# DMA transposes in place of TensorE transposes in an eight-core attention and mixture-of-experts kernel

### Which function is being tuned?

```python
xn  = layernorm(x)                                  # x: 32 x 2048 x 1024, float32
q, k, v = split(xn @ W_qkv.T)
s   = softmax(q @ k.T / 32) @ v @ W_out.T
top2 gates of softmax(xn @ gate_W), normalised -> cw
f   = xn + sum over 8 experts e of cw[:, e] * (relu(xn @ W1[e] + b1[e]) @ W2[e] + b2[e])
out = x + s * silu(f)
```

### What does the change do?

Three turnings move from TensorE to DMA: the gathered tokens of each unit (SP's queue, SBUF to SBUF), the tokens of batches 2 and 3 (SP's queue, straight from `xn_scr`, four pieces of 512 tokens per batch), and the probabilities of batches 2 and 3 (ScalarE's queue, SBUF to SBUF, into two alternating buffers). The TensorE transposes, their PSUM copies, the plain loads of these tokens (`stage_load`, `load_x3`) and the waits that went with them are gone. Batches 0 and 1 stay as they were.

```diff
+        attnT2 = [attnT[:, :].rearrange("p (k q) -> p k q", k=QT),
+                  xntm[:, :, :].rearrange("p n (k q) -> p (n k) q", q=128)]
...
 (GpSimd, tokens)
-                        g.wait_ge(t_ft, n - 3)
+                        g.wait_ge(d_xt[j % 2], 32 * (j // 2))
...
 (SP)
-            for n in range(NST - 4):
-                store_y(n)
+            def unit_features(j):
+                if j == 0:
+                    q.wait_ge(v_d, D_ALL)
+                elif j == 1:
+                    q.wait_ge(v_id, 2)
+                else:
+                    q.wait_ge(t_m1, HIDC * (j - 1))
+                for ti in range(2):
+                    n = 2 * j + ti
+                    q.wait_ge(d_xg[n % 4], 16 * (n // 4 + 1))
+                    q.dma_start_transpose(xT[j % 2][:, :, ti * 128:(ti + 1) * 128],
+                                          xg[n % 4]).then_inc(d_xt[j % 2], 16)
+            def batch_features(b):
+                for k in range(4):
+                    q.dma_start_transpose(xf[b][:, :, k * 512:(k + 1) * 512],
+                                          xn_d[b * S + k * 512:b * S + (k + 1) * 512, :]).then_inc(d_xf[k], 16)
+            unit_features(0)
+            unit_features(1)
+            for j in range(NU - 2):
+                store_y(2 * j)
+                store_y(2 * j + 1)
+                unit_features(j + 2)
             q.wait_ge(t_m1, HIDC * (NU - 1))
-            q.wait_ge(t_ft, NST)
-            (four stage_load of the tokens of batch 2)
...
+            store_y(NST - 4)
+            store_y(NST - 3)
+            q.wait_ge(t_m2, 4 * (NU - 1))
+            batch_features(2)
+            store_y(NST - 2)
+            store_y(NST - 1)
...
+            for k in range(4):
+                q.wait_ge(d_y[k], 16 * Y_STORES[k])
+            q.wait_ge(t_m2, 4 * NU)
+            batch_features(3)
             for i in range(2 * QT):
...
-                if i < QT - 2:
-                    load_x3(i + 2)
...
 (TensorE, context)
+                if b >= 2:
+                    t.wait_ge(d_at[n % 2], 16 * (n // 2 - QT + 1))
                 for k in range(QT):
-                    if half == 0 and k % 8 == 0:
+                    if b < 2 and half == 0 and k % 8 == 0:
                         t.wait_ge(a_at, 2 * n + 1 + k // 8)
-                    o = t.matmul(pb[6 + half][:, :], attnT[:, k * 128:(k + 1) * 128],
+                    o = t.matmul(pb[6 + half][:, :],
+                                 attnT2[n % 2][:, k, :] if b >= 2 else attnT[:, k * 128:(k + 1) * 128],
...
 (TensorE, hidden)
-                    t.wait_ge(v_ft, 2 * j + 2)
+                    t.wait_ge(d_xt[j % 2], 32 * (j // 2 + 1))
...
 (TensorE, order of the work)
-                else:
-                    unit_transposes(0)
...
-                        to_features(2 + hd % 2, stage[hd])
-                if j < NU - 1:
-                    unit_transposes(j + 1)
...
-                attn_transposes(b, 0)
...
-                        to_features(4, xntm[:, qt % 2, :])
...
-                    if qt < QT - 1:
-                        attn_transposes(b, qt + 1)
...
 (ScalarE)
             def exps(b, qt):
                 n = b * QT + qt
                 s.wait_ge(v_nm, n + 1)
+                if n > 2 * QT:
+                    s.wait_ge(d_at[(n - 1) % 2], 16 * ((n - 1) // 2 - QT + 1))
...
+            def turn_attn(b, qt):
+                n = b * QT + qt
+                if n == 2 * QT:
+                    s.wait_ge(v_y, 4 * NU)
+                    for k in range(4):
+                        s.wait_ge(d_xf[k], 32)
+                elif n >= 2 * QT + 2:
+                    s.wait_ge(t_c, 2 * (n - 1))
+                s.wait_ge(a_ex, 4 * n + 4)
+                s.dma_start_transpose(attnT2[n % 2], attn_sb[:, :]).then_inc(d_at[n % 2], 16)
...
                     s.activation(own_yA, ownf, AF.Tanh, scale=0.5).then_inc(a_tw, 1)
-                    (copy of a turned tile of batch 3 out of PSUM)
+                    if qt < QT - 1:
+                        turn_attn(b, qt + 1)
                     if i < 2 * QT - 1:
                         s.wait_ge(p_ao, i + 1)
                         normal(NT + 2 * i + 2, i + 1, oldf[:, :], a_fo)
-                    if qt < QT - 1:
-                        evict_attn(b, qt + 1)
```

More of the change, by code:

```diff
@@ L165, in build_program @@
         d_x = sems("d_x", 4)
-        d_xs, d_ss, d_sl, d_x3 = sems("d_xs", 7), sems("d_ss", 2), sems("d_sl", 2), sems("d_x3", 2)
+        d_xs, d_ss, d_sl, d_xf = sems("d_xs", 7), sems("d_ss", 2), sems("d_sl", 2), sems("d_xf", 4)
         d_mn, d_m, d_n = sem("d_mn"), sem("d_m"), sem("d_n")
@@ L169, in build_program @@
         d_w1, d_w2, d_b1, d_b2 = sems("d_w1", 2), sems("d_w2", 2), sems("d_b1", 2), sems("d_b2", 2)
-        d_st = sems("d_st", 4)
+        d_xt, d_at = sems("d_xt", 2), sems("d_at", 2)
         d_yao, d_ybo, d_yaw, d_ybw = (sem(n) for n in ("d_yao", "d_ybo", "d_yaw", "d_ybw"))
@@ L175, in build_program @@
         t_s, t_tr, t_c, t_dp = (sem(n) for n in ("t_s", "t_tr", "t_c", "t_dp"))
-        t_ft, t_m1, t_m2, t_oh = sem("t_ft"), sem("t_m1"), sem("t_m2"), sem("t_oh")
+        t_m1, t_m2, t_oh = sem("t_m1"), sem("t_m2"), sem("t_oh")
         a_ln, a_rs, a_mf, a_q, a_v = (sem(n) for n in ("a_ln", "a_rs", "a_mf", "a_q", "a_v"))
-        a_ex, a_at, a_de, a_h, a_lt = (sem(n) for n in ("a_ex", "a_at", "a_de", "a_h", "a_lt"))
+        a_ex, a_at, a_de, a_h = (sem(n) for n in ("a_ex", "a_at", "a_de", "a_h"))
         a_fo, a_fw, a_to, a_tw = (sem(n) for n in ("a_fo", "a_fw", "a_to", "a_tw"))
@@ L184, in build_program @@
         v_oh, v_id = sem("v_oh"), sem("v_id")
-        v_ft, v_y, v_co, v_cw = sem("v_ft"), sem("v_y"), sem("v_co"), sem("v_cw")
+        v_y, v_co, v_cw = sem("v_y"), sem("v_co"), sem("v_cw")
         Y_STORES = [len(range(s, NST, 4)) for s in range(4)]
@@ L358, in load_x @@
                     if c < 4:
-                        q.wait_ge(a_lt, QT)
+                        q.wait_ge(t_m1, HIDC * (NU - 1))
                     else:
@@ L395, in sp @@
                 store_s(1, qt)
-            for n in range(NST - 4):
-                store_y(n)
-            q.wait_ge(t_m1, HIDC * (NU - 1))
-            q.wait_ge(t_ft, NST)
[L402 to L408, removed]
+            def unit_features(j):
[20 more added lines that the diff above has]
+                unit_features(j + 2)
+            q.wait_ge(t_m1, HIDC * (NU - 1))
             q.wait_ge(d_mn, 16)
@@ L411, in sp @@
             q.dma_start(out=R[0][:, 8192:16384], in_=mn_d[:, 8192:16384]).then_inc(d_n, 16)
-            for n in range(NST - 4, NST):
-                store_y(n)
+            store_y(NST - 4)
[4 more added lines that the diff above has]
+            store_y(NST - 1)
             def load_s(i):
@@ L418, in load_s @@
                 q.dma_start(out=s_sb[:, i % 2, :], in_=s_d[i * 128:(i + 1) * 128, :]).then_inc(d_sl[i % 2], 16)
[L420 to L427, removed]
             for n in range(4):
@@ L431, in sp @@
                 load_s(i)
-                load_x3(i)
+            for k in range(4):
+                q.wait_ge(d_y[k], 16 * Y_STORES[k])
+            q.wait_ge(t_m2, 4 * NU)
+            batch_features(3)
             for i in range(2 * QT):
@@ L515, in queries @@
                         t.wait_ge(a_h, HIDC * NU)
-                        t.wait_ge(a_lt, QT)
                         t.wait_ge(d_m, 16)
@@ L524, in queries @@
                         t.wait_ge(v_lt, b * QT + 4 * tq + 4)
-                    elif b == 3:
-                        t.wait_ge(a_lt, 2 * QT)
+                    else:
+                        t.wait_ge(d_xf[tq], 16 * (b - 1))
                 for hc in range(HC):
@@ L576, in attn_transposes @@
                     t.wait_ge(v_id, 2)
[L577 to L582, removed]
                 for part in range(2):
@@ L605, in context, with hidden @@
                 o.then_inc(t_c, 1)
-            def unit_transposes(j):
-                for ti in range(2):
-                    n = 2 * j + ti
+            def hidden(j, hd):
+                if hd == 0:
                     if j == 0:
                         t.wait_ge(a_ex, 8 * QT)
-                    else:
[L613 to L621, removed]
-                    t.wait_ge(v_ft, 2 * j + 2)
+                    t.wait_ge(d_xt[j % 2], 32 * (j // 2 + 1))
                     t.wait_ge(d_w1[j % 2], 16 * (j // 2 + 1))
@@ L746, in pe @@
                         scores(b, qt + 1)
-                    if b == 2:
-                        t.wait_ge(d_x3[qt % 2], 16 * (qt // 2 + 1))
-                        t.wait_ge(a_at, 2 * (b * QT + qt) + 1)
-                        to_features(4, xntm[:, qt % 2, :])
                     context(b, qt, 0)
                     context(b, qt, 1)
-                    if qt < QT - 1:
-                        attn_transposes(b, qt + 1)
         def act(s):
@@ L859, in act @@
                                  AF.Relu, bias=b1g[:, j % 2, hd:hd + 1]).then_inc(a_h, 1)
```

(6 more changed lines are left out.)

### What does the profiler show before the change?

One profiled execution on the slowest core, in us unless ns is written; L12 is line 12 of the kernel. 1 busy time (PEld: TensorE's weight loads), 2 busy tenths in 40 slices (PEclk: granted clock), 3 DMA queues, 4 the chain that ended last, 5 costly groups with the idle time before them and its releaser, 6 DMA issues.

```text
span 3962.3 us, 61377 instructions; the slowest of 8 cores (3944.7 to 3962.3 us)
## 1 busy us (share of the span) xinstructions
PE 3640.9 (92%) x23602; PEld 2170.6 (55%) x23602; DVE 1175.3 (30%) x2180; ACT 1141.7 (29%) x2355; POOL 802.9 (20%) x766
## 2 busy tenths in 40 slices
PE   5676788999989999999999999999999998889987
PEld 2232344444556676767666666767676644444443
DVE  3222455653211111111111111111111007760786
ACT  1121232223312222222222222222222335553454
POOL 0000011110012112121212122121212004540554
PEclk9787899999999999999999999999999999999998
DMA  9999999980241716226161251614311407870776
GB/s 185 153 167 162 153 173 171 121 130 19 70 141 49 245 49 213 81 69 224 57 236 52 96 194 65 229 59 170 123 54 53 151 16 253 264 249 1 232 247 217
DMA packets 166363, 554.24 MB, mean 140 GB/s; under 512 B 41792, under 2 KB 42048, under 8 KB 161472
## 3 DMA queue, kind: packets, MB, share of 16 engines
q0 software_dynamic: 94560, 322.74, 35.6%
q1 hardware_dynamic: 71520, 227.57, 17.1%
HBM read 978.94 MB, written 204.47 MB: 299 GB/s over the span
## 4 chain that ended last, share of the span: by engine, by line
PE 68%; DMA 19%; DVE 8%; issue 3%; POOL 1%; ACT 1%; another core or an unknown queue 1%; DVEq 0%; SPq 0%; POOLq 0%; ACTq 0%
PE pb L644 24%; PE pb L627 24%; DMA xa<-x 11%; DMA r<-y_scr,pos_i 4%; PE pb L528 4%; PE pb L548 4%; PE pb L561 4%; PE pb L602 3%; DVE oldf L1094 3%; DVE r L1094 2%; DVE asc L945 2%; PE pb L616 2%; DMA gw_sb<-gw 1%; PE pb L473 1%; DMA xn_scr<-spare 1%
## 5 line engine op out<-in xcount | busy, mean ns | idle before, releaser
L644 PE MATMUL pb<-r 128*128 128x512 bf16 x4544 | 993.8, 379 | 0.0
L858 ACT ACTIVATE r<-pb,b1g 128x256 bf16<-128x256 f32 x1136 | 477.3, 470 | 1569.3 <-PE pb L627 1569.3
L644 PEld LDWEIGHTS pb<-r 128*128 128x128 bf16 x4544 | 442.0, 98 | 520.6 <-issue 2.2
L627 PE MATMUL pb<-oldf,r 128*128 128x256 bf16 x4608 | 511.4, 273 | 0.0
L627 PE MATMUL pb<-xa,r 128*128 128x256 bf16 x4480 | 494.8, 273 | 0.0
L602 PE MATMUL pb<-r,attnT 128*128 128x512 bf16 x2048 | 466.8, 386 | 18.9 <-ACT attnT L802 18.9
L627 PEld LDWEIGHTS pb<-oldf,r 128*128 128x128 bf16 x4608 | 450.2, 98 | 59.5
L561 PE MATMUL pb<-r 128*128 128x512 bf16 x2048 | 470.4, 389 | 2.6 <-ACT r L779 2.6
L627 PEld LDWEIGHTS pb<-xa,r 128*128 128x128 bf16 x4480 | 438.4, 98 | 58.2
L257 POOL DMA_INDIRECT r<-w2s,widx x71 | 70.5, 993 | 1680.5 <-ACT r L858 1433.0
L602 PEld LDWEIGHTS pb<-r,attnT 128*128 128x128 bf16 x2048 | 200.4, 99 | 260.7 <-issue 40.2
(11 more groups left out here) (150 smaller groups left out, 2626.0 us busy)
## 6 DMA issues: line engine op xcount, KB each, us to landing
y_scr<-r SPq DMA_DIRECT2D x142, 512.0 KB, 2.8
xa<-x SPq DMA_DIRECT2D x128, 512.0 KB, 7.2
w1s<-w POOLq DMA_DIRECT2D x64, 512.0 KB, 23.6
w2s<-w POOLq DMA_DIRECT2D x64, 512.0 KB, 22.5
out<-xa SPq DMA_DIRECT2D x64, 512.0 KB, 5.1
s_scr<-s_sb SPq DMA_DIRECT2D x32, 256.0 KB, 11.8
s_sb<-s_scr SPq DMA_DIRECT2D x32, 256.0 KB
xn_scr<-xntm SPq DMA_DIRECT2D x31, 256.0 KB, 19.9
```

The lines of the kernel that those rows point to most:

```text
L627: o = t.matmul(pb[hd % 4 // 2][:, (hd % 2) * UT:(hd % 2 + 1) * UT], W1[j % 2][:, hc * DH + hd * 128:hc * DH + (hd + 1) * 128], xT[j % 2][: ...
L644: o = t.matmul(pb[4 + 2 * ti + half][:, :], hbuf[:, hd, ti * 128:(ti + 1) * 128], W2[j % 2][:, hd * H + half * 512:hd * H + (half + 1) * 512],
L858: s.activation(hbuf[:, hd, :], pb[hd % 4 // 2][:, (hd % 2) * UT:(hd % 2 + 1) * UT], AF.Relu, bias=b1g[:, j % 2, hd:hd + 1]).then_inc(a_h, 1)
```

### How fast was the old version?

| | |
|---|---|
| median of 3 runs | 3982.83 us (3977.84 to 4001.19) |
| profiled execution's own time | 3963.9 us |
| its span on the slowest core | 3962.3 us (cores: 3944.7 to 3962.3) |
| mean granted TensorE clock, die 0 and die 1 | 0.972 and 0.974 |
| busy: TensorE, VectorE, ScalarE, GpSimd | 92%, 30%, 29%, 20% |
| DMA share and rate, 1250 to 3240 us | 0.35, 121 GB/s |
| DMA share and rate, 3240 to 3600 us | 0.65, 215 GB/s |
| DMA share and rate, 3600 to 3962 us | 0.58, 191 GB/s |

### Faster or slower?

Change in run time: +4.8%.

The change made the kernel slower: the ratio to the kernel before is 1.0485, with a 95% interval of 1.0391 to 1.058. It took 4161.82 and 4197.28 us, against 3977.84 to 4001.19 us before. (In some executions one die runs at a clearly lower granted clock, whatever the kernel; times and ratios here leave those out, except for the weights in rows of 4 KB, where all three executions were such.) All profile lines of after are from the execution of 4197.28 us.

The account below looks back on a forecast made before the run. The prediction took TensorE to bound the expert units and the loop of VectorE and gather the last two batches' attention. 3983 - 75 - 8 + 64 gave about 3962, rounded to 3960 us, 8 times in 10 between 3880 and 4120 us.

Parts of the forecast that it names:

- TensorE bounds the units, and its transposes are worth 1.06 us in each of 71, 75 us: In the 71 expert units: TensorE sets the pace without gaps, so removing its 1.06 us block of 16 transposes saves 75 us.
- The DMA transposes are queued one unit ahead of their use and so stay hidden: In the expert units: two 256 KB DMA transposes, queued about 28 us ahead of use, should cost TensorE no wait.
- In the attention of the last two batches nothing is gained, and the gathers land 2 us later in each of 32 tiles, 64 us: Last two batches' attention: VectorE and gather set the pace; a 512 KB DMA transpose per tile delays the gather, losing 64 us.
- the 5 that was assumed: In the last two batches' attention: a 512 KB DMA transpose needs about as long as a 512 KB gather, 5.1 us.
- The sum: Whole kernel: 3983 less 75 (units), less 8 (last unit's transposes), plus 64 (attention), about 3962, rounded to 3960 us.
- The strongest way to the other side: In the attention loop: DMA transposes, several times slower than gathers, hold 16 engines; 6 us per tile, 192 us, about 4090 us.

### Why was the prediction wrong?

The main cause: at each change of expert the units' DMA transposes run beside the gathers of that expert's weights, 4 MB each, and take up to 90 us to land where their median is 3.6. TensorE waits for its tokens 108 to 285 us per core. The mean is 218.5 us, of which 190 lie at the changes of expert and 28 in the first unit. That is more than twice the 90 us that the change saves in the units. With the tokens of the units back on TensorE and the rest of the change kept, the ratio to the kernel before was 0.9986 (0.9961 to 1.001). With all DMA transposes kept and the weights loaded only once, no wait for tokens was left but the first unit's, and the kernel took 3933.6 us against 3974.81 to 3992.66 us before.

Point by point:

- *TensorE bounds the units, and its transposes are worth 1.06 us in each of 71, 75 us.* Right in kind. Where no weights move, a unit went from 28.68 to 27.78 us, 0.90 us, or 64 us in all. The rows of before had this number too: from the start of the 16 transposes to the start of the output block (the matmuls by W2) it is 0.90 us, as their 1.06 us overlaps the matmuls on both sides. With the weights loaded once, the whole stretch of units fell from 2061 to 2071 us to 1975 us, about 90 us less, since the last unit's 16 groups of transposes and a wait for tokens near the start went too.
- *The DMA transposes are queued one unit ahead of their use and so stay hidden.* This is the step that failed. It holds for 3.6 us, and I took one length for all units. At a change of expert two things come together. The tokens stand behind 4 MB of W2 in GpSimd's queue and land 18.0 us after their issue, not 4.0, so the transposes start with 19 us of lead in place of 26. And then they run beside W1 and the next W2 for up to 90 us, which overruns what is left. The DMA share of this stretch in the profile before, 0.35, is a mean: it was 0.07 to 0.24 from 1380 to 1520 us, between two changes of expert, and 0.99 from 1320 to 1360 us, at one. The kernel before had the late tokens too, but behind them came only 1.06 us of TensorE, and its units waited 13 to 17 us per core for token gathers in all.
- *The same step in the first unit.* Its transposes stand behind the last stores of the attention in SP's queue, and TensorE waits 27 to 30 us for them on every core, with plain copies in their place as well. Turned earlier in that attention, as in the order below, they cost at most 6.4 us.
- *How it splits.* Plain copies of the same bytes in the same places left 74 us of waits in the mean at the changes of expert, never more than 14.8 us at a time: late start and shared engines, which no run here parts. That the move transposes makes it 190 us. A packet of a 32 KB weight row takes at most 3.7 us in the kernel before, and at most 3.4 beside plain copies; beside the transposes some take 24 to 29 us, and in the longest wait the engines together move 62 to 95 GB/s. Halving the rows to 16 KB lowered the waits to 124 us. That the packets of the two hold each other up is what all this points to; by what mechanism inside the engines is not shown. The Trainium skill, DMA: Bandwidth & Descriptors, Queues, rings and completion order, says that each engine goes round its rings and drains one packet from each in turn. By that rule small packets wait behind large ones, which no run here shows by itself; a 32 KB packet that itself takes 28 us does not follow from it. The same page of the Trainium skill, Rules for kernel authors, says: "A transpose next to ordinary DMAs needs nothing". The sentence is on what must be waited for; for the time, this case's 3.6 against 90.4 us says otherwise.
- *In the attention of the last two batches nothing is gained, and the gathers land 2 us later in each of 32 tiles, 64 us.* The first half was right: the loop of VectorE and the gather sets the pace there, and TensorE's transposes were not in it. The size was off: 12 to 18 us in all, about 0.5 us per tile. 512 KB landed in 6.4 us in the median, close to the 5 that was assumed, but the gather of the loop, 5.7 to 6.5 us before, took under 7 us in most turns after.
- *The sum.* 3983 - 75 - 8 + 64 is 3964, not 3962; this changes nothing in what follows.
- *The strongest way to the other side, a DMA transpose that holds the 16 engines, for about 4090 us.* The right kind of event in the wrong stage: I looked for it in the attention, where the engines were 80% busy on average, and it came in the units, where they are idle most of the time but full at each change of expert. The time, 4162 to 4197 us, lies above the range's end of 4120 us.

What remains open: an order that has the gain without the loss. Turning the tokens before the weights are gathered took the waits for tokens to 0 to 6 us, but W2 then came late (25 to 60 us of waits per core), and the kernel was 0.7% slower than before. On its slowest core 44.5 us of waits for ScalarE's ReLU came on top, whose cause is open; on five of the other cores, where that wait was about 5 us or less, the units were faster than before by 2 to 35 us.

### What carries over to other kernels?

Work that moves from a bound engine to DMA is paid for at the moments when DMA is fullest: read the DMA share of those moments, not of the stage, and look for what stands ahead in the issuing queue. A DMA transpose should not be in flight beside gathers of large rows if somebody waits for its end. And when two transfers are put in order to keep them apart, the one that comes second needs slack of its own.

### What did the runs show of the hardware?

- A DMA transpose of 256 KB from SBUF to SBUF landed in 3.6 us, one of 512 KB in 6.4 us beside other traffic, one of 1 MB from HBM in 7.5 us (medians). The packets are of 256 bytes.
- Beside 4 MB gathers of 32 KB rows the same 256 KB took up to 90.4 us on the slowest core (94.5 on another), and single 32 KB packets up to 28.9 us, where 3.7 us was the most before.
- An issue of DMA transposes holds its queue: two took 2.97 us of SP's queue where no weights moved, and 34.38 us beside the weights.
- TensorE's granted clock was 0.50 (1.2 GHz of 2.4) from 2150 to 2200 us, in a wait of 77 us, and the next block of 128 matmuls took 17.02 us and not 14.14. After the other waits for tokens on that core, of 9 to 65 us, it took 15.5 to 16.7 us, so each cost 1.3 to 2.9 us more than itself.
